# Last chunk of the softmax output formed turned, with the head, tails and masks of a four-layer transformer kernel reordered

## The diff under test

In the four phases that subtract maxima on TensorE, the last chunk's values take the place of the weights of the matmul (32 columns) and the exponentials become its moving data (128 columns); the output is turned, VectorE copies it to a new tile `OTL`, and TensorE turns it back before the division. In the head, 6 zero matmuls stand instead of 10 and 1 instead of 3; the second piece of the first layer's weights is issued from ScalarE's DMA queue; one tile's pads are filled by GpSimd; and two-column conditioning sums need no wait between two operations. In the rotary phase the mask matmuls of the four score banks are issued in two pairs before the projection, in place of zero matmuls. In the window and top-16 phases the bias matmuls are issued earlier, and in the top-16 phase the turning of the reciprocals comes later in TensorE's queue. Semaphore declarations are left out below.

```diff
@@ -179,9 +179,10 @@
         PT = sb("PT", [P, NCH, CH, P])
         OT = sb("OT", [P, P])
+        OTL = sb("OTL", [P, P])
         rsum = sb("rsum", [P, NCH, CH])
         ON = sb("ON", [P, P])
-        ONT = sb("ONT", [P, SHIFT + P])
+        ONT = sb("ONT", [P, P])
         sums = sb("sums", [P, CH, NCH])
@@ -366,7 +369,7 @@
 
         def last_out():
-            return bank(2, 0, CH * VALS).rearrange("p (j d) -> p j d", d=VALS)[:, :, 0:VH]
+            return bank(2, 256, 256 + P).rearrange("p (j d) -> p j d", d=VALS)[:, :, 0:VH]
 
@@ -410,7 +413,6 @@
             sp.dma_start(FIRST[:, :], first).then_inc(loaded["first"], 16)
             sp.dma_start(W[0][:, 0:W0_QKV], w_dram[0][:, 0:W0_QKV]).then_inc(loaded["w0_ada"], 16)
-            sp.dma_start(W[0][:, W0_QKV:W0_MID], w_dram[0][:, W0_QKV:W0_MID]).then_inc(loaded["w0_qkv"], 16)
             sp.dma_start(W[0][:, W0_MID:W0_REST], w_dram[0][:, W0_MID:W0_REST]).then_inc(loaded["w0_mid"], 16)
@@ -438,6 +440,11 @@
                 pool.tensor_tensor(rstd[:, :], var_eps[:, :], minus_half[:, :], ALU.pow).then_inc(rstd_done.sem, 1)
 
+            def value_pads2():
+                pool.memset(VC[2][:, :, :, HD + 1:], 0.0)
+                pool.memset(VC[2][:, :, 0, 0:HD + 1], 0.0)
+                pool.memset(VC[2][:, :, 1:, HD:HD + 1], 1.0).then_inc(ready["pads2"], 1)
+
             def centring():
@@ -529,6 +536,7 @@
                 if p == 0:
                     centre_x()
+                    value_pads2()
                     gates(0)
@@ -553,6 +561,7 @@
         def _(act):
             act.dma_start(X0[:, :], x).then_inc(loaded["x"], 16)
+            act.dma_start(W[0][:, W0_QKV:W0_MID], w_dram[0][:, W0_QKV:W0_MID]).then_inc(loaded["w0_qkv"], 16)
             act.wait_ge(ready["pads"], 1)
@@ -876,7 +886,7 @@
                 if p == 6:
                     values_hidden(BSET, 3, NHB).then_inc(made["values_made"], 1)
-                    idle(2, BXT)
+                    open_masked(0, 2)
                 if p == 7:
@@ -1011,11 +1021,17 @@
 
                 n, c = nk(PHASES[p]), NCH - 1
+                flat = values_of(p)[0:n, :, :, :].rearrange("p c j d -> p (c j d)")
                 for j in (2 * half, 2 * half + 1):
-                    ins = pe.matmul(bank(2, VALS * j, VALS * j + VALS), PT[0:n, c, j, :],
-                                    values_of(p)[0:n, c, 1 + j, :], start=True, stop=True)
+                    at = (c * (CH + 1) + 1 + j) * VALS
+                    ins = pe.matmul(PS[32 * j:32 * j + 32, 2, 0:P], flat[:, at:at + VALS], PT[0:n, c, j, :], start=True,
+                                    stop=True, skip_group_check=True)
                 if half:
                     ins.then_inc(pv_last_done.sem, 1)
+
+            def turn_last(p):
+                pe.wait_ge(ot_last_ready.sem, ot_last_ready.count(p))
+                pe.transpose(bank(2, 256, 256 + P), OTL[:, :], ident).then_inc(ot_last_T_done.sem, 1)
 
@@ -1059,12 +1075,14 @@
                     open_scores(p)
                     pe.wait_ge(kept["m2_0_kept" if p == 1 else "m2_2_kept"], 2)
+                if p == 0:
+                    idle(2, 0)
                 if PHASES[p] == ROPE:
-                    idle(1, 0)
+                    open_masked(2, NCH)
                     pe.wait_ge(kept["values_kept"], 1)
                 project(p)
                 if PHASES[p] == ROPE:
-                    open_masked(p)
+                    open_masked_turned(p)
                 elif p == 1:
@@ -1101,6 +1119,7 @@
                 last_values(p, 1)
                 attention_biases(p)
+                turn_last(p)
                 if p == 1:
@@ -1108,13 +1127,16 @@
                 project_out(p)
 
-            def open_masked(p):
+            def open_masked(c0, c1):
 
                 pe.wait_ge(ready["masks"], 4)
-                for c in range(NCH):
+                for c in range(c0, c1):
                     pe.matmul(bank(c, 0, CH * P), ident_b[:, :],
                               self_mask_b[:, :].unsqueeze(1).broadcast_to([P, CH, P]), start=True, stop=False,
                               skip_group_check=True)
+
+            def open_masked_turned(p):
+
                 for c in (2, 1, 3):
@@ -1133,7 +1155,8 @@
                 idle(2, 0)
                 scores(p)
-                idle(5, BQ)
+                idle(3, BQ)
+                attention_biases(p)
                 pe.wait_ge(wexp_done.sem, wexp_done.count(p, 1))
@@ -1156,8 +1179,6 @@
                 pe.wait_ge(pt_last_ready[1].sem, pt_last_ready[1].count(p))
                 values(p, 3, stop=True, j0=2)
-                attention_biases(p)
-                idle(1, BXT)
                 add_output(p)
@@ -1194,7 +1215,8 @@
                 transposes(p, 1)
                 idle(4, 1)
-                idle(5, 1)
+                attention_biases(p)
+                idle(3, 1)
                 pe.wait_ge(kept["e2o_a_kept"], 1)
@@ -1204,14 +1226,13 @@
                 pe.wait_ge(sel_last.sem, sel_last.count(p, 3))
                 last_transposes(p, 1)
-                turn_over(p)
                 pe.wait_ge(pt_ready[2].sem, pt_ready[2].count(p))
                 values(p, 2)
                 pe.wait_ge(pt_last_ready[0].sem, pt_last_ready[0].count(p))
                 values(p, 3, j1=2)
+                turn_over(p)
                 pe.wait_ge(pt_last_ready[1].sem, pt_last_ready[1].count(p))
                 values(p, 3, stop=True, j0=2)
-                attention_biases(p)
                 add_output(p)
@@ -1293,12 +1314,12 @@
 
             pe.wait_ge(ready["zeros"], 1)
-            idle(10, 0)
+            idle(6, 0)
             pe.wait_ge(loaded["first"], 16)
             pe.wait_ge(loaded["w0_ada"], 16)
             pe.wait_ge(ready["silu"], 1)
             cols(0, "ada", 0, 2, BSET).then_inc(made["ada0_made"], 1)
-            idle(3, BXT)
+            idle(1, 0)
             for p, kind in enumerate(PHASES):
@@ -1323,7 +1344,7 @@
 
             def value_pads():
-                for v in [V, *VC]:
+                for v in (V, VC[0], VC[1]):
                     dve.memset(v[:, :, :, HD + 1:], 0.0)
@@ -1352,8 +1373,13 @@
                                       ALU.add).then_inc(kept["gates0_kept"], 1)
                     return
-                i = {"ada0": 0, "cols0": 3, "cols1": 1}[step]
-                done = cols_sum[f"cols_sum{i}"]
+                if n == 2:
+                    src = wide_cols(src, 2, src_at)
+                    dve.tensor_tensor(dst[:, 0:1], src[:, 0:1], vcol(l, name), ALU.add)
+                    dve.scalar_tensor_tensor(dst[:, 1:2], src[:, 1:2], 1.0, vcol(l, name, 1), ALU.add,
+                                             ALU.add).then_inc(kept[f"{step}_kept"], 1)
+                    return
+                done = cols_sum["cols_sum1"]
                 dve.tensor_tensor(dst, wide_cols(src, n, src_at), vcol(l, name, 0, n), ALU.add).then_inc(done, 1)
@@ -1553,7 +1579,8 @@
                     return
                 dve.tensor_tensor(ONT[:, 0:SHIFT], bank(src, P - SHIFT, P), OVER[:, P - SHIFT:], ALU.mult)
-                dve.tensor_tensor(ONT[:, SHIFT:], bank(src, 0, P), OVER[:, :], ALU.mult).then_inc(onT_ready.sem, 1)
+                dve.tensor_tensor(ONT[:, SHIFT:P], bank(src, 0, P - SHIFT), OVER[:, 0:P - SHIFT],
+                                  ALU.mult).then_inc(onT_ready.sem, 1)
 
@@ -1566,12 +1593,14 @@
                 dve.reciprocal(rsum[:, 0:NCH - 1, :], parts[:, :, :, HD]).then_inc(rsum_ready.sem, 1)
                 dve.wait_ge(pv_last_done.sem, pv_last_done.count(p))
-                dve.reciprocal(rsum[:, NCH - 1, :], last[:, :, HD]).then_inc(last_rsum_ready.sem, 1)
+                dve.tensor_copy(OTL[:, :], bank(2, 0, P)).then_inc(ot_last_ready.sem, 1)
                 dve.wait_ge(rsum_ready.sem, rsum_ready.count(p))
                 on = ON[:, :].rearrange("p (c j d) -> p c j d", c=NCH, d=HD)
                 dve.tensor_tensor(on[:, 0:NCH - 1, :, :], parts[:, :, :, 0:HD],
                                   rsum[:, 0:NCH - 1, :].unsqueeze(3).broadcast_to([P, NCH - 1, CH, HD]),
                                   ALU.mult).then_inc(on_ready.sem, 1)
+                dve.wait_ge(ot_last_T_done.sem, ot_last_T_done.count(p))
+                dve.reciprocal(rsum[:, NCH - 1, :], last[:, :, HD]).then_inc(last_rsum_ready.sem, 1)
                 dve.wait_ge(last_rsum_ready.sem, last_rsum_ready.count(p))
```

More of the change, by code:

```diff
@@ L247, in flags @@
             return {n: sem(n) for n in names}
-        ready = flags("silu", "zeros", "consts", "ident2", "centring", "x_init", "pads",
+        ready = flags("silu", "zeros", "consts", "ident2", "centring", "x_init", "pads", "pads2",
                       "row_zeros", "first_row", "masks", "rope_w", "x_copied",
@@ L260, in build @@
                      "cols2_copied")
-        cols_sum = flags("cols_sum0", "cols_sum1", "cols_sum2", "cols_sum3")
+        cols_sum = flags("cols_sum1", "cols_sum2")
```

(3 more changed lines are left out.)

## The program it belongs to

```python
# stage 0: self attention (masked keys: none here), cross attention over 77 context tokens, GELU MLP
x = x + g1 * (softmax(q @ k.T * SCALE) @ v @ W_so + b_so)     # 16 heads of 8
x = x + softmax(q @ kc.T * SCALE + mask) @ vc @ W_co + b_co
x = x + g2 * (gelu(h @ W_m1 + b) @ W_m2 + b)
# stage 1: attention in windows of 64 (rolled by 32), cross attention over the 16 largest scores, SwiGLU
attn = softmax(top_k(scores, 16)); o = attn @ v[top_i]
# stage 2: rotary self attention with a 128 x 128 mask, cross attention, tanh-GELU MLP
q, k = rope(q), rope(k); s = where(mask, q @ k.T / sqrt(HD), min); x = x + g * softmax(s) @ v @ W_out
# stage 3: prototypes, then experts
evidence = softmax(nx @ Wq @ (bank @ Wk).T) @ bank @ Wv
out = x + sigmoid(silu(c @ G1) @ G2) * (sum_e router_e * expert_e(c) @ out_w + out_b)
```

## The kernel as it stood

| | before |
|---|---|
| median of 3 runs | 113.07 us (113.02 to 113.17) |
| the profiled execution | 113.22 us |
| its span on the slowest core, core 2 | 111.4 us (cores 110.2 to 111.4) |
| granted TensorE clock, every core | 1.000 |
| busy: PE, PEld, DVE, ACT, POOL | 90%, 65%, 50%, 53%, 21% |
| chain that ended last: PE, issue, ACT, POOL, DVE | 56%, 14%, 13%, 8%, 7% |
| zero matmuls, line 800 | 68, 21.4 us busy |

### Profiler output for the unedited kernel

The page is one execution under the profiler, slowest core; times in us unless marked ns, Lnnn a source line. Parts: engine busy times, 40 slices in busy tenths (PEclk is TensorE's granted clock), DMA queues, the critical chain, the costliest instruction groups (busy, mean ns, idle before and its releaser), DMA issues.

```text
span 111.4 us, 2380 instructions; the slowest of 8 cores (110.2 to 111.4 us)
## 1 busy us (share of the span) xinstructions
PE 100.0 (90%) x895; PEld 72.9 (65%) x895; DVE 56.2 (50%) x247; ACT 58.8 (53%) x175; POOL 23.1 (21%) x61
## 2 busy tenths in 40 slices
PE   6979999999988989999889789898999899998980
PEld 2447987679884547559555559266755676796870
DVE  6516864463123794279999445254632343012372
ACT  5612813297355672426779445392814296458660
POOL 6700202000234060200996520110001000113000
PEclk9999999999999999999999999999999999999999
DMA  3799999995000000000000000000000000000000
GB/s 92 114 269 325 342 304 373 334 323 230 12 0 0 9 0 0 0 0 0 6 0 6 0 0 0 0 0 6 0 0 0 6 0 0 0 6 3 0 0 24
DMA packets 1884, 7.75 MB, mean 70 GB/s; under 512 B 464, under 2 KB 1232, under 8 KB 1488
## 3 DMA queue, kind: packets, MB, share of 16 engines
q1 hardware_dynamic: 1728, 7.53, 21.6%
q10 hardware_dynamic: 144, 0.07, 0.2%
HBM read 7.53 MB, written 0.07 MB: 68 GB/s over the span
## 4 chain that ended last, share of the span: by engine, by line
PE 56%; issue 14%; ACT 13%; POOL 8%; DVE 7%; ACTq 0%; POOLq 0%; DVEq 0%
PE PS L800 8%; PE PS L804 7%; PE PS L976 4%; POOL rstd L439 4%; PE PS L1227 3%; PE PS L1006 3%; ACT HT L584 3%; PE PS L955 3%; PE PS L817 3%; PE PS L1015 3%; ACT E L654 2%; DVE MX L1458 2%; PE PS L894 2%; PE PS L985 2%; ACT square L567 2%
## 5 line engine op out<-in xcount | busy, mean ns | idle before, releaser
L800 PE MATMUL PS<-zero_b 128*128 128x512 bf16 x68 | 21.4, 425 | 0.9 <-POOL zero_b L428 0.9
L439 POOL TENSOR_TENSOR rstd<-var_eps,minus_half 128x1 f32<-128x1 f32 x10 | 5.6, 558 | 52.0 <-ACT square L567 52.0
L1458 DVE TENSOR_REDUCE MX<-PS 128x4 f32<-128x512 f32 (+2 forms) x20 | 9.8, 545 | 6.3 <-PE PS L955 5.7
L800 PEld LDWEIGHTS PS<-zero_b 128*128 128x128 bf16 x68 | 7.4, 115 | 6.2 <-issue 3.3
L562 ACT ACT_TABLE_LOAD x8 | 10.3, 1283 | 0.1
L627 ACT ACTIVATE E<-PS,MX 128x128 f32<-128x128 f32 (+2 forms) x24 | 6.0, 342 | 7.5 <-DVE MX L1458 7.5
L976 PE MATMUL PS<-FIRST,MX 128*128 128x128 f32 (+1 forms) x48 | 7.1, 278 | 0.6 <-DVE MX L1458 0.5
L584 ACT ACTIVATE HT<-PS,AG 128x128 f32<-128x128 f32 x8 | 3.7, 458 | 5.9 <-PE PS L894 5.9
L985 PE MATMUL PS<-FIRST,E 128*77 128x128 f32 (+1 forms) x34 | 5.6, 280 | 1.0 <-POOL E L482 0.6
L572 ACT ACTIVATE XN<-PS,rstd 128x128 f32<-128x128 f32 x9 | 3.3, 368 | 6.0 <-POOL rstd L439 6.0
L976 PEld LDWEIGHTS PS<-FIRST,MX 128*128 128x128 f32 (+1 forms) x48 | 5.2, 141 | 1.6 <-DVE MX L1458 1.6
(11 more groups left out here) (289 smaller groups left out, 226.8 us busy)
## 6 DMA issues: line engine op xcount, KB each, us to landing
W<-in_w SPq DMA_DIRECT2D x1, 2052.5 KB, 22.2
W<-in_w SPq DMA_DIRECT2D x1, 1920.0 KB, 13.7
W<-in_w SPq DMA_DIRECT2D x1, 1600.0 KB, 17.2
W<-in_w SPq DMA_DIRECT2D x1, 768.0 KB, 8.2
W<-in_w SPq DMA_DIRECT2D x1, 320.0 KB, 5.9
W<-in_w SPq DMA_DIRECT2D x1, 192.0 KB, 5.3
W<-in_w SPq DMA_DIRECT2D x1, 128.0 KB, 3.4
TABLES<-in_tables SPq DMA_DIRECT2D x1, 128.0 KB, 13.9
```

The source lines that it names most:

```text
L439: pool.tensor_tensor(rstd[:, :], var_eps[:, :], minus_half[:, :], ALU.pow).then_inc(rstd_done.sem, 1)
L800: pe.matmul(bank(at, 0, 512), zero_b[:, :].broadcast_to([P, P]), zero_b[:, :].broadcast_to([P, 512]), start=True, stop=True)
L1458: dve.tensor_reduce(MX[:, c, :], bank(c, 0, CH * n).rearrange("p (h k) -> p h k", h=CH), AX.X, ALU.max, negate=True).then_inc(max_done.sem, 1)
```

## Measured

New time over old: 1.0285, so slower.

The changed kernel takes 116.13 us (median of 4 runs, 116.09 to 116.79) against 113.04 us beside it: the ratio is 1.0285, with a 95% interval of 1.0269 to 1.0301. It is 3.1 us slower. The profiled execution took 116.16 us, and its slowest core, core 7, has a span of 114.4 us.

A forecast was written before the change was run, and what follows sets the result against it. The prediction took the kernel as one chain of short handovers, where only what the chain waits for counts. Gains of 1.6 us less a 1.4 us loss made it 0.2 us faster, 112.85 us; 8 in 10 for 111.9 to 114.1 us.

The forecast's parts named there:

- the detour: Four attention tails: the last chunk's extra copy and turn make each phase 0.35 us later, 1.4 us in all.
- the head's gain: Head: four fewer zero matmuls, and two fewer behind the columns, start the first modulation some 0.8 us earlier.
- The term of a copy and a turn: Attention tails: the detour from the copy's start to the reciprocal lasts 0.71 us, as for the first three chunks.
- The start of the new copy: Attention tail: the new copy can start at about 82.0 us, behind the reciprocal at 81.88.
- The 0.1 us that was to come back: Attention tail: the other chunks' 0.23 us multiply no longer stands behind the last reciprocal, giving back 0.1 us.
- the rival case: Head: with fewer zero matmuls TensorE reaches its high clock later; about 114.3 us with the self phase's real matmuls slow.
- strongest way to the other side: Head: TensorE reaches its high clock later with fewer zero matmuls; about 114.3 us if the self phase keeps that pace.
- The three gains in the middle: Rotary phase, top-16 tail and window tail: gains of 0.35, about 0.3 and about 0.15 us.
- The rotary masks: Rotary phase: four mask matmuls, 0.86 us of the chain, move ahead of the projection; 0.35 us is won.
- The window tail: Window tail: biases and a zero matmul go from before the last matmul, winning about 0.15 us.
- The top-16 tail: Top-16 tail: most of 0.57 us of value matmuls go ahead of the turned reciprocals, winning about 0.3 us.

## Review

### Why the prediction was wrong: the detour was sized at half, and the head's gain became a loss

The main cause of the 3.1 us is the detour of the last chunk's output in four attention tails. With the old last chunk put back in the changed kernel, the stretch from the first scores to the end fell from 104.57 to 101.76 us, 0.70 for each of the four phases; put alone into the kernel before, the detour took it from 113.08 to 115.80 us. (The first scores are the first matmuls of keys and queries in the first phase; the time from there to the end differs by at most 0.2 us between most cores of one kernel, while the head before them differs by more than 1 us.)

**The detour, forecast at 0.35 us a phase, 1.4 in all: the sign was right, the size was half.** The term of a copy and a turn, 0.71 us from the copy's start to the reciprocal, was right: it measured 0.71 (83.81 to 84.52). Two other terms missed.

- The start of the new copy. The forecast had it right behind the first reciprocal, 0.1 us later; it came 0.35 us later. The copy waits for the matmuls of the last chunk's second half. Their weights are 32 columns wide, and their load started 0.26 us after that of the turning matmul ahead of it, while before the 128-column loads of the same place started 0.01 us after it. With both halves put ahead of the turn, the copy came 0.15 us after the reciprocal, the stretch behind the first scores was 1.15 to 1.17 us shorter, and the kernel took 115.12 us (114.75 to 115.98), 1.0 less.
- The 0.1 us that was to come back because the multiply of the other chunks no longer stands between the last reciprocal and the last multiply. It didn't: from the last reciprocal to the turning of ON it was 0.46 us after and 0.47 before. The last multiply started 0.22 us after that reciprocal without the other multiply between them, and 0.24 us with it.

The Trainium skill, TensorEngine Tiling (Array Packing), section Key Properties, says that changing the tiling mode, and not just the tile, drains TensorE. The traces agree with it: a 32-column load behind a full-width turning matmul starts 0.26 us after that matmul's load in each of the four tails, and in the top-16 tail of both kernels (62.46 to 62.72 us before, 64.57 to 64.83 after). No run here shows that a drain is what fills the 0.26 us. The run with both halves ahead shows that their place in the queue costs it.

**The head, forecast 0.8 us faster, was about 0.7 us slower.** The failed step was to count the removed zero matmuls only as time in TensorE's queue and to leave their effect on its pace to the rival case. The forecast also passed over two zero matmuls that the change puts right before the first projection. With six instead of ten and a gap until the first weights land, the first projection took 0.76 to 0.77 us on five cores, 0.69 on one and 0.49 on two; before it took 0.49 on all eight. From the modulation to the first scores the slowest core took 2.36 us, and 1.68 before. With the zero matmuls back the projection took 0.49 on all eight again and the kernel took 115.44 us (115.18 to 115.80), 0.69 less than 116.13 (116.09 to 116.79). On the slowest core nothing was won in the queue either: its first weights landed 4.26 us after their issue (3.4 on the slowest core before), so the conditioning columns started at 5.49 us against 5.12, and the modulation at 7.43 against 7.47. The granted clock of these stretches reads 1.00 in the profile, so it doesn't tell the two paces apart; the durations do. In the head the 512-column zero matmuls start 0.43 us apart, and later three of them take 0.65 us of the chain in the rotary tail, 0.22 each: those are its levels of 1.2 and 2.4 GHz. The Trainium skill, TensorE: Matmul & The Clock Gate, section "Wait — 56ns, not 53.3ns?", has 426.7 and 215.7 ns between the starts of such matmuls at the two levels, and the traces agree. The forecast's strongest way to the other side named this pace with 114.3 us; the mechanism was there, but it was the smaller part.

**The three gains in the middle, forecast 0.8 us together, were 0.49.** That is the stretch behind the first scores with the old last chunk put back, 101.76 against 102.25 us. Phase by phase 0.44 of it is found. The rotary masks brought 0.25 of 0.35 us: the keys were ready only 0.28 us before TensorE took them in the kernel before (75.20 and 75.48 us). The window tail brought 0.07 of 0.15, as its last matmul now waits for VectorE. The top-16 tail brought 0.12 of 0.3: there twelve of the sixteen value matmuls go ahead, but the first of them wait for a copy of VectorE that ends at 63.86 us and so they hold back the turning of the reciprocals, which starts 0.20 us after its data are there (before 0.05), and the last four still pay the 0.26 us behind it that all sixteen paid before. With tail and zero matmuls both undone, what is left of the change took 112.69 against 112.99 us, a gain of 0.2% (ratio 0.9978, 0.9966 to 0.9991).

The sum with the measured terms is 2.8 for the tails, less 0.5 for the middle, plus 0.7 for the head: 3.0 of the 3.1 us.

One thing stays open. The head with few zero matmuls cost more in one kernel than in another: taking it back won 0.69 us with the new tail and 1.85 with the old one (114.54 to 112.69), though the head's code is the same. In the profiled executions the slowest cores differ: first scores at 9.79 and at 10.26 us, and at the slow pace for 1.81 us instead of 1.15 in the second; 0.32 us of that comes from the conditioning columns, which started at 5.49 and 5.81 us as the first weights landed. Whether the tail has a part in it, or the pace fell so by chance in four runs each, was not tried.

### What to carry to other kernels

In a chain of short handovers, count a new link by its whole round trip: a copy and a turn of 0.29 and 0.33 us cost 0.71 us to the next reader, as the rows of the existing detour had shown before the change, and TensorE's weight loads that became shorter (0.58 to 0.14 us busy for the second half) won nothing, since nobody waited for them. Before filler matmuls are taken out of a head, look at the durations of the first real matmuls on all cores: the slowest core sets the time, and the cores of the changed kernel differed by 2.2 us at the first scores. Put narrow-weight matmuls together, ahead of a full-width one that has to wait for data anyway.

### What the runs showed of the hardware that was not expected

- A load of 32-column weights behind a full-width turning matmul started 0.26 us after that matmul's own load, in the four attention tails with the new last chunk and in the top-16 tail of both kernels; in the four tails of the kernel before, a 128-column load in the same place started at most 0.01 us after it.
- Where the filler was thinned, TensorE's pace differed between cores of one execution: the first projection took 0.49 us on some and 0.76 on others, and on some cores, not always the latest, the slow pace lasted into the scores (1.94 and 1.45 us instead of 1.15 in the changed kernel, 1.81 and 1.66 with the old last chunk put back).
- The conditioning weights of 128 KB landed 2.3 to 3.5 us after their issue in the kernel before, and 2.9 to 4.3 in the changed one; moving the piece that shared the time back to the other queue left the kernel's time at 116.09 us.
